# Keys and queries built once per head and spread by 0/1 products, in a two-layer gated cross-attention kernel

### Which function is being tuned?

```python
def _L0_xattn_ref(query, key, value, mask, Wq, Wk, Wv, Wu, bu):   # query = layernorm(x), key = value = ctx
    scale = DK ** 0.25                                            # H, DK = 16, 8
    q = jnp.einsum('bsd,hdk->bhsk', query, Wq) / scale
    k = jnp.einsum('bsd,hdk->bhsk', key, Wk) / scale
    v = jnp.einsum('bsd,hdk->bhsk', value, Wv)
    scores = jnp.einsum('bhsk,bhtk->bhst', q, k)
    scores = jnp.where(mask[:, None, :, :] == 0, jnp.float32(-1000000000.0), scores)
    attn = jax.nn.softmax(scores, axis=-1)
    out = jnp.einsum('bhst,bhtk->bhsk', attn, v)
    ...
    return out @ Wu + bu
# third block, of ctx alone: K = ctx @ Wk + bk; V = ctx @ Wv + bv; K_hat = cos(K @ Wr + br)
```

### Which lines change?

Keys and queries are made by one float32 product each, with the weights as they come. ScalarE writes the high half of each in float16 (scaled there), VectorE the low half. Products with matrices of zeros and ones over 32 rows (`copies`) then put high, high and low parts (high, low, high for the queries) into the rows of each group. ScalarE evicts the front two groups and VectorE the back two. All four diagonal blocks are now copied by VectorE. GpSimd zeroes the diagonal tile; before, VectorE did. The first weights are loaded by SyncE's queue, third in it, and no longer by ScalarE's. Nine wide products of zeros at the start become seven, and 26 of 128 columns are put between the next steps. Of the second layer's context work, the projection `z` now stands between row scores 2 and 3 of the first tile and the centred weights `cen` after them, where both stood before the first turned maxima. The new step on VectorE `q_back:1` stands before the first shift.

```diff
-        ROWB, VB, SCB, QB, AVB, TB, UPB, DOWNB = 0, 4, 4, (5, 6), (6, 3), 7, 0, (7, 6)
-
-        QPART = {(0, 0): (0, NG // 2, QB[0]), (0, 1): (NG // 2, NG, 3), (1, 0): (0, NG, QB[1])}
+        ROWB, VB, V1B, SCB, QB, AVB, TB, UPB, DOWNB = 0, 1, 4, 4, (5, 0), (6, 3), 7, 0, (7, 6)
+        KB, QCOPYB, CTXB = 6, 4, 5
+        K_PLAIN, K_LOW, Q_PLAIN, Q_LOW = range(4)
+        IN_PARTS = {K_PLAIN: slice(0, 2), K_LOW: slice(2, 3), Q_PLAIN: slice(0, 3, 2), Q_LOW: slice(1, 2)}
...
+        def row_place(g):
+            return quarters(ROWB + 2 * ((g + 1) % 2))
...
-                warm:7:9 kx xn0_t vx xn0_t:1 q q:0:1 q:1 row kc row:0:1 z cen max row:0:2 row:0:3 sc sc:0:1 row:1
+                warm:7:7 fill:7:2 kx fill:7:10 k_cp fill:7:4 xn0_t xn0_t:1 fill:7:6 q vx q_cp q:1 fill:2:4 row q_cp:1
+                row:0:1 kc max row:0:2 z row:0:3 cen sc sc:0:1 row:1
                 av max:0:1 row:1:1 row:1:2 sc:0:2 av:0:1 row:1:3 max:1 sc:0:3 sc:0:4 av:0:2 av:0:3 av:0:4 sc:1
...
-                norm0 mask rq xn0 xn0:1 k_rows k_dve k_dve:0:1 q k_dve:0:2 vr q:0:1 row row:0:1 q:1 max row:0:2
+                norm0 k_lo mask rq xn0 xn0:1 k_back k_dve k_dve:0:1 q_lo k_dve:0:2 k_dve:0:3 q_back q_lo:1 vr row
+                row:0:1 q_back:1 max row:0:2
                 scales row:0:3 row:1 max:0:1 row:1:1 max:1 row:1:2 row:1:3 attn max:1:1 proj norm1 xn1 xn1_t w_fp8
...
-                wk wq idents kx xn0_t xn0_t:1 vhi q k_act:0:3 q:0:1 q:1 kc gates z cen sc sc:0:1 w_up w_up:0:1
+                idents k_hi k_front xn0_t xn0_t:1 q_hi q_front q_hi:1 vhi q_front:1 kc gates z cen sc sc:0:1 w_up w_up:0:1
...
-                ident norm0 centre bias x_bu sums bias:1 bias_r zred w_lo w_lo:0:1 w_lo:0:2 norm1 w_gate w_fp8
+                ident zeros norm0 centre bias bias:1 sums x_bu bias_r zred w_lo w_lo:0:1 w_lo:0:2 norm1 w_gate w_fp8
...
+            sp.dma_start(first_sb[:, :], w_first[:, :]).then_inc(first_in, 16)
...
+            def zeros(*_):
+                nc.gpsimd.memset(kdiag[:, :, :, :].rearrange("p g j t -> p (g j t)").bitcast(F32), 0.0
+                                 ).then_inc(kdiag_zero, 1)
+                nc.gpsimd.memset(v_col[:], 0.0)
+                nc.gpsimd.memset(bias_rest[:], 0.0)
+                nc.gpsimd.memset(one_col[:], 0.0).then_inc(pool_zeros, 1)
...
-            def keys(*_):
+            def keys_high(*_):
+
+                act.wait_ge(k_mm, 1)
+                nc.scalar.activation(k_hi[:, :], ps[:, KB, 0:T], ACT.Copy, scale=QK_SCALE).then_inc(k_hi_set, 1)
+
+            def front_keys(*_):
 
                 act.wait_ge(ctx_in, 16)
-                act.wait_ge(k_mm, 1)
-                nc.scalar.activation(k_hi[:, :, :], quarters(ROWB), ACT.Identity, bias=cst("one")
-                                     ).then_inc(k_hi_set, 1)
-
-            def key_block(_, j):
-
-                act.wait_ge(k_st_set, 1)
-                act.wait_ge(kdiag_zero, 1)
-                r = slice(ROWS * j, ROWS * j + ROWS)
-                nc.scalar.activation(kdiag[r, :, j, :], k_st[r, :, :], ACT.Copy).then_inc(k_ready, 1)
-
-            def spread(dst, src):
-
-                return nc.scalar.activation(
-                    dst[:, :, 0:MROW].rearrange("p h (r k) -> p h r k", k=DK),
-                    src.rearrange("p (h k) -> p h k", k=DK).unsqueeze(2).broadcast_to([P, H, 3, DK]),
-                    ACT.Copy, scale=float(DK) ** -0.25)
-
-            def key_weights(*_):
-                act.wait_ge(ctx_in, 16)
-                act.wait_ge(pool_zeros, 2)
-                spread(wk_x, wk0).then_inc(wkx_set, 1)
-
-            def query_weights0(*_):
-                act.wait_ge(first_in, 16)
-                act.wait_ge(pool_zeros, 2)
-                spread(wq_x, w_a("wq0")).then_inc(wqx_set, 1)
...
+            def queries_high(s, _):
+                act.wait_ge(q_mm[s], 1)
+                nc.scalar.activation(q_hi[:, s, :], q_place(s), ACT.Copy, scale=QK_SCALE).then_inc(q_hi_set[s], 1)
+
+            def front_queries(s, _):
+                act.wait_ge(q_copied[s], 1)
+                nc.scalar.activation(qst[:, s, 0:2, :], q_copies(s, 0, 2), ACT.Copy).then_inc(q_front[s], 1)
...
-            def key_rows(*_):
+            def keys_low(*_):
 
                 dve.wait_ge(k_hi_set, 1)
-                nc.vector.scalar_tensor_tensor(out=k_st[:, :, :], in0=k_hi[:, :, :], scalar=cst("k_part"),
-                                               in1=quarters(ROWB), op0=ALU.mult, op1=ALU.add).then_inc(k_st_set, 1)
+                nc.vector.scalar_tensor_tensor(out=k_lo[:, :], in0=ps[:, KB, 0:T], scalar=QK_SCALE, in1=k_hi[:, :],
+                                               op0=ALU.mult, op1=ALU.subtract).then_inc(k_lo_set, 1)
+
+            def back_keys(*_):
+
+                dve.wait_ge(k_copied, 1)
+                settled(nc.vector.tensor_scalar(k_st[:, 2:NG, :], ps[:, ROWB + 2:ROWB + NG, 0:T], cst("one"), None,
+                                                ALU.add))
...
-            def query_parts(s, k):
-
-                dve.wait_ge(q_hi_set[s], k + 1)
-                nc.vector.scalar_tensor_tensor(out=q_rows(qst, s, k), in0=q_rows(q_hi, s, k), scalar=cst("q_part"),
-                                               in1=q_place(s, k), op0=ALU.mult, op1=ALU.add
-                                               ).then_inc(q_ready[s], 1)
+            def queries_low(s, _):
+
+                dve.wait_ge(q_hi_set[s], 1)
+                nc.vector.scalar_tensor_tensor(out=q_lo[:, s, :], in0=q_place(s), scalar=QK_SCALE, in1=q_hi[:, s, :],
+                                               op0=ALU.mult, op1=ALU.subtract).then_inc(q_lo_set[s], 1)
+
+            def back_queries(s, _):
+                dve.wait_ge(q_copied[s], 1)
+                nc.vector.tensor_copy(qst[:, s, 2:NG, :], q_copies(s, 2, NG)).then_inc(q_back[s], 1)
 
             def row_max(s, g):
                 dve.wait_ge(row_mm[s], g + 1)
                 nc.vector.tensor_reduce(neg_max[:, s, g, :].rearrange("p (j r) -> p j r", r=ROWS)[:, :, MROW],
-                                        quarters(ROWB + 2 * (g % 2)), X, ALU.max, negate=True
+                                        row_place(g), X, ALU.max, negate=True
...
-            nc.vector.memset(kdiag[:, :, :, :].rearrange("p g j t -> p (g j t)").bitcast(F32), 0.0).then_inc(kdiag_zero, 1)
-            dve.wait_ge(kdiag_zero, 1)
+            settled(nc.vector.memset(copies[:, :, :].rearrange("p n c -> p (n c)").bitcast(F32), 0.0))
+            dve.wait_ge(diag_set, 1)
+            settled(nc.vector.tensor_scalar(col_less_row[:, :], diag[:, 0:ROWS], ROWS - 1, None, ALU.bitwise_and))
+            for n in (K_PLAIN, K_LOW, Q_PLAIN, Q_LOW):
+                dst = copies[:, n, :].rearrange("p (j r k) -> p j r k", j=HG, k=DK)[:, :, IN_PARTS[n], :]
+                src = col_less_row[:, :].rearrange("p (j k) -> p j k", k=DK).unsqueeze(2).broadcast_to(
+                    [P, HG, dst.shape[2], DK])
+                nc.vector.tensor_scalar(dst, src, 0.0, 1.0, ALU.is_equal, ALU.mult).then_inc(copies_set, 1)
...
-                pe.wait_ge(wkx_set, 1)
-                for g in range(NG):
-                    last = nc.tensor.matmul(quarters(ROWB)[:, g, :],
-                                            wk_x[:, HG * g:HG * g + HG, :].rearrange("p h r -> p (h r)"),
-                                            ctx_sb[:, :], start=True, stop=True)
-                last.then_inc(k_mm, 1)
+                pe.wait_ge(ctx_in, 16)
+                nc.tensor.matmul(ps[:, KB, 0:T], wk0, ctx_sb[:, :], start=True, stop=True).then_inc(k_mm, 1)
+
+            def key_copies(*_):
+
+                pe.wait_ge(copies_set, 2)
+                pe.wait_ge(k_lo_set, 1)
+                for n, src in ((K_PLAIN, k_hi), (K_LOW, k_lo)):
+                    for g in range(NG):
+                        r = slice(ROWS * g, ROWS * g + ROWS)
+                        last = nc.tensor.matmul(ps[:, ROWB + g, 0:T], copies[r, n, :], src[r, :],
+                                                start=(n == K_PLAIN), stop=(n == K_LOW))
+                last.then_inc(k_copied, 1)
...
             def turn_xn0(s, _):
                 pe.wait_ge(ident_set, 1)
                 pe.wait_ge(xn_ready[s], 1)
+                if s == 1:
+                    pe.wait_ge(k_front_set, 1)
                 nc.tensor.transpose(ps[:, QB[s], 0:P], xn[:, 0, s, :], ident[:, :]).then_inc(xn0_tr[s], 1)
 
-            def queries(s, k):
-                pe.wait_ge(wqx_set, 1)
+            def queries(s, _):
+                pe.wait_ge(first_in, 16)
                 pe.wait_ge(xn0_t_ready[s], 1)
-                a, b, n = QPART[s, k]
-                for g in range(a, b):
-                    last = nc.tensor.matmul(ps[:, n, P * g:P * g + P],
-                                            wq_x[:, HG * g:HG * g + HG, :].rearrange("p h r -> p (h r)"),
-                                            xn0_t[:, s, :], start=True, stop=True)
```

(146 more changed lines are left out.)

18 lines of the change are left out of this document (4 added, 14 removed).

### What does the profiler show before the change?

One profiled execution on the slowest core, in us unless ns is written; L12 is line 12 of the kernel. 1 busy time (PEld: TensorE's weight loads), 2 busy tenths in 40 slices (PEclk: granted clock), 3 DMA queues, 4 the chain that ended last, 5 costly groups with the idle time before them and its releaser, 6 DMA issues.

```text
span 55.0 us, 1462 instructions; the slowest of 8 cores (54.1 to 55.0 us)
## 1 busy us (share of the span) xinstructions
PE 47.5 (86%) x543; PEld 35.6 (65%) x543; DVE 38.2 (69%) x121; ACT 29.6 (54%) x68; POOL 25.0 (45%) x55
## 2 busy tenths in 40 slices
PE   4999989797999999799999999999999796968200
PEld 2339949565766777465989999999998561613000
DVE  2853749898997095762893786588968839889840
ACT  0860596754299469708799865407388315214000
POOL 5968810039988897818431900000490041463400
PEclk9999999999999999999999999999999999999997
DMA  0699698998100000000000000000000000000011
GB/s 0 145 278 172 164 288 298 339 327 274 41 12 0 0 0 0 12 0 0 0 12 6 0 6 0 0 12 0 0 6 0 0 0 0 0 0 0 0 48 48
DMA packets 1591, 3.42 MB, mean 62 GB/s; under 512 B 176, under 2 KB 1200, under 8 KB 1328
## 3 DMA queue, kind: packets, MB, share of 16 engines
q1 hardware_dynamic: 1296, 3.05, 19.5%
q10 hardware_dynamic: 288, 0.28, 1.6%
HBM read 3.20 MB, written 0.13 MB: 61 GB/s over the span
## 4 chain that ended last, share of the span: by engine, by line
PE 67%; DVE 21%; issue 3%; ACT 2%; POOL 1%; DVEq 0%; ACTq 0%
PE ps L1100 12%; PE ps L1036 9%; PE ps L1159 7%; PE ps L967 4%; PE ps L970 4%; PE ps L898 4%; PE ps L1082 4%; PE ps L1004 3%; PE ps L1083 3%; PE ps L1084 3%; DVE acc L786 3%; PE ps L1009 2%; DVE inv_sum L736 2%; DVE kdiag L683 2%; DVE k_st L668 2%
## 5 line engine op out<-in xcount | busy, mean ns | idle before, releaser
L363 POOL TENSOR_TENSOR rstd<-mv,half_neg 128x1 f32<-128x1 f32 (+1 forms) x7 | 4.1, 582 | 14.6 <-DVE mv L649 14.6
L1159 PE MATMUL ps<-const-float32-0.0 128*128 128x512 bf16 x24 | 7.9, 474 | 0.8 <-PEq L1234 0.8
L1100 PE MATMUL ps<-w_sb,h_sb 128*128 128x128 f32 x64 | 8.4, 279 | 0.0
L550 ACT ACTIVATE probs<-ps 128x512 f32<-128x512 f32 x10 | 5.6, 596 | 5.0 <-PE ps L1009 4.6
L1100 PEld LDWEIGHTS ps<-w_sb,h_sb 128*128 128x128 f32 x64 | 7.6, 192 | 0.2 <-issue 0.2
L714 DVE TENSOR_REDUCE neg_max<-ps 128x4 f16<-128x616 f32 x8 | 6.3, 804 | 0.8 <-PE ps L970 0.7
L786 DVE SCALAR_TENSOR_TENSOR acc<-ps,wx,acc 128x128 f32<-128x128 f32 x14 | 4.9, 351 | 1.6 <-PE ps L1100 1.1
L575 ACT ACTIVATE h_sb<-ps 128x512 f32<-128x512 f32 x8 | 4.6, 589 | 2.2 <-PE ps L1084 2.1
L1082 PE MATMUL ps<-xn_hi,w_hi 128*128 128x128 f16 x32 | 5.7, 219 | 0.0
L1083 PE MATMUL ps<-xn_lo,w_hi 128*128 128x128 f16 x32 | 5.7, 219 | 0.0
L1084 PE MATMUL ps<-xn_hi,w_lo 128*128 128x128 f16 x32 | 5.7, 219 | 0.0
(11 more groups left out here) (196 smaller groups left out, 111.9 us busy)
## 6 DMA issues: line engine op xcount, KB each, us to landing
w_sb<-w SPq DMA_DIRECT2D x2, 1024.0 KB, 10.3
rest_sb<-w_rest SPq DMA_DIRECT2D x1, 263.5 KB, 6.3
ctxw_sb<-w_ctx SPq DMA_DIRECT2D x1, 193.0 KB, 4.7
mask_sb<-mask SPq DMA_DIRECT2D x1, 154.0 KB, 4.0
ctx_wk_sb<-ctx_wk ACTq DMA_DIRECT2D x1, 148.5 KB, 2.8
x_sb<-x SPq DMA_DIRECT2D x1, 128.0 KB, 2.7
first_sb<-w_first ACTq DMA_DIRECT2D x1, 128.0 KB, 4.2
out<-x SPq DMA_DIRECT2D x2, 64.0 KB, 1.6
```

The lines of the kernel that those rows point to most:

```text
L550: nc.scalar.activation(probs[:, s, u, :], bank(SCB + n % 2), ACT.Exp).then_inc(probs_ready, 1)
L1100: last = nc.tensor.matmul(down_place(s, e), h_sb[:, s, 2 * e + c, :], w2_sb[:, 2 * e + c, :], start=(c == 0), stop=(c == 1))
L1159: nc.tensor.matmul(bank(idle), zero.broadcast_to([P, P]), zero.broadcast_to([P, 4 * P]), start=True, stop=True)
```

### What were the times without the change?

| | us |
|---|---|
| measured, median of 3 runs (lowest, highest) | 57.25 (56.98, 57.48) |
| the profiled execution: time, span of its slowest core | 56.85, 55.0 |
| TensorE busy (share of the span) | 47.5 (86%) |
| VectorE, ScalarE, GpSimd busy | 38.2, 29.6, 25.0 |
| idle of TensorE in 6.99 to 12.9 us: before the queries, before the first row scores, before the first turned maxima | 0.23, 0.35, 0.35 |

### Faster or slower?

Run time went up by 1.5%.

The change made the kernel slower: 57.90 us against 57.22 us (medians of 9 executions each; lowest 57.64 and 56.87). The ratio is 1.0146, with a 95% interval of 1.0119 to 1.0172. All ratios here leave out executions in which some cores ran slower than in the rest, while medians include them, so where the two differ the ratio counts.

What follows compares the result with a forecast made beforehand. TensorE was taken as full from 12.90 us (busy 7.07 of 7.10 us), so the start of its score stage (14.26 us) counts; scores 0.3 to 0.5 us earlier gave 57.25 - 0.45 = 56.8 us, range 56.1 to 57.7 in 8 of 10.

Steps and rivals of the forecast that it cites:

- the forecast gain of 0.45: At the start of TensorE's score stage: scores start 0.3 to 0.5 us earlier, taken as 0.45 off 57.25 us.
- The first row scores 1.2 us earlier: In the opening serial chain feeding TensorE: cheaper key products and parts bring first row scores to about 9.1 us.
- The moved products, priced at 0.26 + 0.21 us: Second-layer projection and centring product, moved from a wait into TensorE's full stretch, cost 0.26 and 0.21 us there.
- The turn of the maxima 0.4 us further behind the row scores: Second tile's query back half, about 0.45 us, stands before the turn, which comes at about 12.1 us, 0.8 earlier.
- Nothing later takes back or adds: After scores start, TensorE is full, so nothing later changes the gain.
- The bad case, at 57.8 us: Half-clock copies and fillers, VectorE idling between query parts, row scores at 9.9 us and moved products give 57.8 us.
- Products of zeros as fillers: In the opening on TensorE: dense fillers, with 32-row copies, run one after another at half clock, toward 57.8 us.

### Why was the prediction wrong?

The prediction was 56.8 us with a range of 56.1 to 57.7, and the kernel took 57.90, slower by 1.46% (1.19 to 1.72). The main cause of the slowdown is that the second layer's projection z and the centred weights (`cen`) were moved from a wait of TensorE into the stretch where it is full, together with the evictions that chain them: from the first turned maxima to the second scores the changed kernel takes 0.96 us longer (1.94 + 0.62 against 1.16 + 0.44), on every core. With this move alone made in the kernel before, and one wait more for z than the change has, that distance grew by 1.32 us, the turn came 0.22 us earlier, and the time rose by 2.4% (1.1 to 3.7).

Two terms of the prediction's sum failed. In medians of the cores, where the span grew by 0.70 us, the forecast gain of 0.45 missed by 1.15: 0.68 at the start of the row scores, 0.49 at the moved products, less 0.10 at the turn. The rest is 0.12, by which the 0.45 of the sum exceeded its own terms (1.2 less 0.4 less 0.47 gives 0.33), and the few hundredths by which the marks do not add up to the span.

- **The first row scores 1.2 us earlier.** This step failed by more than half, and is the larger part of the miss: they came 0.52 us earlier (9.54 against 10.06 us, medians of eight cores). The key products did begin 0.65 us earlier (4.00 against 4.65), as nothing spreads the weights any more. But from there to the row scores the new path takes 5.57 us (median of the distances), and the old one took 5.20, though its products and evictions are shorter. The prediction let the key chain set the row scores and named a copying round in the query chain without a price. On the slowest core of the changed kernel the last steps are that chain and what stands behind it in TensorE's list: the low query half from 8.80 us, right behind two of the diagonal copies on VectorE (8.30 to 8.77), the copies from 9.24 (0.29 us), the second tile's query product (0.42), four products of zeros (0.23), then the row scores. This is read from the chain of waits; no run took these steps away, so how the missing 0.68 us divide among them stays open. Moving the mask reduction ahead of the low key half started the normalized queries 0.42 us earlier and shortened the distance by only 0.1 us or so. The level of the clock counts as well: where the key product took 0.88 us the distance was 5.61 to 5.65 us, and where it took 0.53 it was 5.23 and 5.32. The sum had also been made on one core, the slowest, whose key products ran at half clock for 2.23 us (1.27 to 1.96 us on the others), so that a part of its gain was that core's own.
- **The moved products, priced at 0.26 + 0.21 us.** This step failed by half. They were priced by their own time on TensorE. But TensorE takes its list in order, and `cen` waits until ScalarE has read z (0.39 us), and the second scores until ScalarE has read `cen` (0.28 us). With z alone moved back ahead of the turn the wait ahead of `cen` went, the time fell to 57.58 us, and the wait of the second scores (0.18 us) stayed. Own time 0.48, waits about 0.3 and 0.18: that is the 0.96.
- **The turn of the maxima 0.4 us further behind the row scores, for the back queries evicted ahead of it.** The mechanism and its price were right: with the back queries of the second tile evicted by ScalarE instead, the distance fell from 2.89 to 2.48 us. The distance grew by 0.30 only, from 2.59, and the kernel before had there a wait for z that the prediction did not count: with z and `cen` moved away it took 2.37.
- **Nothing later takes back or adds.** This held: from the second scores to the end each of three stretches is the same within 0.04 us.
- **The bad case, at 57.8 us.** It had the row scores at 9.9 us and then the moved products at their own time. Its time was near by luck, as two errors nearly cancel: the row scores came at 9.54, and the moved products cost twice their own time.
- **Products of zeros as fillers.** They were in the way on some cores (with the mask reduction first, the key copies began 0.3 us after their data, behind ten fillers), but without the 26 small ones, and with the mask reduction first, the kernel took 59.18 us, with TensorE of the slowest core granted 0.50 of its clock from 7 to beyond 12 us.

Had the move been left out, would the change have won? That was not shown. With both products put back ahead of the turn, but in the other order, the kernel still took 57.56 us, 0.8% over the one before: there they held the turn by 0.25 us, and 0.17 us were lost behind the first weighted values. In its traced execution the median span was 54.85 us against 54.75, so less than the 0.8% shows in the trace, and where the rest lies stays open. With z alone put back the turn came only 0.03 us later, so the wait was still there for z, and the 0.25 us come with `cen` ahead of z. The order of the kernel before, z and then `cen`, was not tried on the new path.

The key product of the changed kernel, with the same instructions, took 0.88 us on some cores and 0.53 on others. The Trainium skill, "TensorE: Matmul & The Clock Gate", section "What's actually happening", says that TensorE starts at the lower level of its clock and that the point at which it rises varies for one kernel. The traces agree.

### What carries over to other kernels?

Price work that moves into a full stretch by its chain, not by its own time: on an engine that runs its list in order, a product whose result another engine must read before the next step costs the read as well, unless enough other work stands between. When two chains of work meet at a step, price both, and see which one ends last once the longer of them has been cut. Read the marks on all cores before summing: here the distances between them, behind the first row scores, were equal to a few hundredths of a microsecond on nearly all cores, where the times of the marks differed by one.

### What did the runs show of the hardware?

- On the slowest core of the kernel without fillers TensorE was busy 0.32, 0.31 and 0.51 us in the three microseconds from 4 us on, and was then granted 0.50, the 1.2 GHz level, from 7 us to beyond 12 although it was full from 8 on. On the slowest core of the changed kernel it was busy 0.69, 1.00, 0.73 and 0.83 us of the four from 4 us on, and the column shows 1.00. A 1.00 there is no proof of full speed: in the kernel without fillers core 0 shows 1.00 from 10 to 11 us, while two passes of row scores take 0.72 us instead of 0.42. There durations tell the level.
- Eight copying products over 32 rows, four with high and four with low parts, took 0.29 us of the chain for 128 columns, the two passes of one float32 product of 128 columns 0.42. Spreading after the product took little of TensorE; the two evictions of the keys that it adds took 0.52 us on ScalarE and 0.53 on VectorE.
- With both moved products put back ahead of the turn, an elementwise product of 128x1 on VectorE took 0.67 us, on all eight cores, when it met GpSimd's addition over 128x256. On one core it ended at 15.27 us and the addition at 15.26. In the changed kernel, where the two did not meet, the same product took 0.15. The Trainium skill, "SBUF — State Buffer", section "SBUF: two separate sides", says that VectorE with two inputs in SBUF and GpSimd reading SBUF take a shared port pair by an exclusive lock, for a whole instruction. The trace agrees with it.
